# A new order of work units on four engines of a fused scan, attention and expert kernel

**Profile.** One profiled execution on the slowest core, in us unless ns is written; L12 is line 12 of the kernel. 1 busy time (PEld: TensorE's weight loads), 2 busy tenths in 40 slices (PEclk: granted clock), 3 DMA queues, 4 the chain that ended last, 5 costly groups with the idle time before them and its releaser, 6 DMA issues.

```text
span 359.3 us, 4873 instructions; the slowest of 8 cores (355.6 to 359.3 us)
## 1 busy us (share of the span) xinstructions
PE 301.0 (84%) x1758; PEld 221.0 (62%) x1758; DVE 232.6 (65%) x410; ACT 171.0 (48%) x347; POOL 82.2 (23%) x71
## 2 busy tenths in 40 slices
PE   3686785285578985996979989989999999999996
PEld 2564442132255643644756767668779788879996
DVE  2544897999989999989473432556564305566661
ACT  1127789344434434626131135357965131687660
POOL 0160264465546453450020110200000102000000
PEclk9999589969989999897565999978999999999999
DMA  7923459644686982200000000002022200023230
GB/s 182 268 91 54 119 116 116 110 83 110 160 149 159 167 196 57 66 0 1 2 0 2 1 2 0 0 2 88 2 89 68 61 7 1 0 68 112 64 92 25
DMA packets 15652, 25.94 MB, mean 72 GB/s; under 512 B 1864, under 2 KB 12276, under 8 KB 15628
## 3 DMA queue, kind: packets, MB, share of 16 engines
q1 hardware_dynamic: 15628, 25.63, 30.6%
HBM read 25.12 MB, written 0.51 MB: 71 GB/s over the span
## 4 chain that ended last, share of the span: by engine, by line
PE 61%; DVE 21%; ACT 6%; issue 4%; DMA 4%; POOL 2%; SPq 1%; DVEq 0%; ACTq 0%; POOLq 0%
PE P L534 16%; DVE ring L1154 9%; PE P L539 6%; PE P L540 6%; DVE P L1145 5%; PE P L601 5%; PE P L689 3%; PE P L741 3%; DMA bc<-state_rows 2%; PE P L764 2%; PE P L765 2%; PE P L766 2%; ACT pT L774 2%; PE P L742 2%; PE P L743 2%
## 5 line engine op out<-in xcount | busy, mean ns | idle before, releaser
L601 PE MATMUL P<-ring,ident 128*128 128x462 f32 (+1 forms) x128 | 56.1, 568 | 21.9 <-POOL ring L1293 21.7
L1293 POOL TENSOR_TENSOR ring<-ring,bc 128x846 f32<-128x846 f32 x32 | 58.6, 1830 | 69.1 <-DVE P L1145 69.1
L774 ACT ACTIVATE abar<-dt,negA 128x282 f32<-128x282 f32 x96 | 43.5, 520 | 45.0 <-DVE ring L1154 43.1
L1154 DVE TENSOR_TENSOR_SCAN ring<-abar,P 128x852 f32<-128x852 f32 x32 | 61.6, 1926 | 1.6 <-ACT abar L774 0.9
L601 PEld LDWEIGHTS P<-ring,ident 128*128 128x128 f32 x128 | 23.8, 200 | 48.1 <-POOL ring L1293 34.5
L1145 DVE TENSOR_TENSOR P<-zu,bc 128x846 f32<-128x846 f32 x32 | 33.5, 1046 | 4.1 <-DMA bc<-state_rows 1.7
L774 ACT ACTIVATE ge<-P,vec 128x282 f32<-128x282 f32 x48 | 23.4, 505 | 19.4 <-PE P L745 19.2
L1268 POOL TENSOR_TENSOR sm<-sm,half 128x6 f32<-128x6 f32 (+1 forms) x8 | 8.8, 1095 | 89.3 <-DVE sm L964 32.1
L534 PE MATMUL P<-ew,ge 128*128 128x192 f32 (+1 forms) x144 | 25.2, 328 | 0.0
L1257 DVE SCALAR_TENSOR_TENSOR h0n<-P,comb,h0n 128x192 f32<-128x192 f32 (+1 forms) x24 | 9.9, 412 | 20.4 <-PE P L766 11.6
L534 PEld LDWEIGHTS P<-ew,ge 128*128 128x128 f32 (+1 forms) x144 | 20.4, 161 | 3.7 <-issue 1.0
(11 more groups left out here) (190 smaller groups left out, 657.9 us busy)
## 6 DMA issues: line engine op xcount, KB each, us to landing
bc<-state_rows SPq DMA_DIRECT2D x32, 282.0 KB, 5.1
ew<-in_ew SPq DMA_DIRECT2D x6, 768.0 KB, 4.4
ew<-in_ew SPq DMA_DIRECT2D x6, 576.0 KB, 4.0
w_mw<-in_mw SPq DMA_DIRECT2D x1, 768.0 KB
pT<-in_cw SPq DMA_DIRECT2D x2, 288.0 KB, 3.5
w_mw<-in_mw SPq DMA_DIRECT2D x1, 576.0 KB
w_wgf<-in_wgf SPq DMA_DIRECT2D x1, 512.0 KB, 6.9
w_wup<-in_wup SPq DMA_DIRECT2D x1, 512.0 KB, 7.7
```

The lines of the kernel that those rows point to most:

```text
L601: last = mm(P[:, bank + i, 0:MD * GB * (cols.stop - cols.start)], ident[:, :], h[:, :, cols], start=(k == 0), stop=(k == S - 1))
L774: return nc.scalar.activation(out_, in_, func, **kw)
L1154: T.tensor_tensor_scan(ring[:, j % NRING, :], abar[:, j % NABAR, :], bx_in_psum(), 0.0, ALU.mult, ALU.add).then_inc(s_h.sem, 1)
L1293: Q.tensor_tensor(v, v, b_or_c(j, 1), ALU.mult).then_inc(s_hc.sem, 1)
```

**Starting point.**

- time, median of 3 runs: 360.25 us (360.14 to 360.47)
- profiled execution: 361.05 us, its span 359.3 us
- spans of the 8 cores: 355.6 to 359.3 us
- TensorE busy: 301.0 us, 84% of the span
- VectorE busy: 232.6 us, 65%
- ScalarE busy: 171.0 us, 48%
- GpSimd busy: 82.2 us, 23%

**Reference program.**

```python
h = concatenate([patch_embedding(x), txt], axis=1)            # 141 tokens x 192
# 1. selective scan block
z = (hn @ W_in.T) * sigmoid(hn @ W_gate.T)                    # width 384
dt = softplus(dt_in @ W_dt.T + b_dt)
A_bar = exp(dt[..., None] * A);  Bx = (dt * z)[..., None] * Bm # 16 states
h_t = A_bar_t * h_(t-1) + Bx_t                                # recurrence along the tokens
y = sum over states (h * Cm) + D_skip * z
x = residual + y @ W_out.T
x = x + (silu(hf @ W_gate_ffn.T) * (hf @ W_up.T)) @ W_down.T
# 2. attention, 12 heads of width 16, then an MLP of 768
x = x + softmax(q @ k.T / 4) @ v @ out_w.T + out_b
x = x + gelu(x @ mlp_w1 + mlp_b1) @ mlp_w2 + mlp_b2
# 3. four experts, the best two weighted by comb
xm = layernorm(x)
for e in range(4):
    out += comb[..., e:e+1] * (gelu(xm @ exp_w1[e] + exp_b1[e]) @ exp_w2[e] + exp_b2[e])
```

**Modification.** The orders of all four engines are replaced; each still has the same units, and the units of one kind and group keep their sequence. The bank placement follows TensorE's new order. One wait differs: the first expert's read-out of token tile t waits for the bias read-out of tile t, where it waited for that of all three tiles.

```diff
--- before.py
+++ after.py
@@ -151,35 +151,39 @@
 
 ORDER = {
     PE_: in_order(
-        "A.conv B.conv A.tr A.z*3 B.tr A.xp A.dt*3 B.z*3 B.xp A.sum_s B.dt*3 A.sum_s*15 A.wout*3 B.sum_s*3 A.tr "
-        "A.gu*2 B.sum_s A.gu*2 B.sum_s*2 A.dn*3 B.sum_s*3 A.tr A.v*4 A.qp*3 B.sum_s*2 A.qk*7 B.sum_s A.qk*5 "
-        "B.sum_s A.S*2 B.sum_s A.S B.sum_s A.S*2 B.sum_s A.mt A.S A.pl A.S A.S2*4 A.S A.ctx A.mt B.wout A.sum "
-        "A.pl B.wout*2 A.S2*4 A.ctx B.tr A.sum B.gu A.ow*3 B.gu*3 A.tr B.dn*3 A.m1*5 B.tr A.m1 B.qp A.m2 B.qk*4 "
-        "A.m2*2 B.qp*2 B.v*2 B.qk*8 A.tr B.v*2 B.S*4 A.gate B.S A.e1*5 B.mt A.e1 B.pl A.cbt B.S A.e1 B.S2*2 "
-        "A.b2*3 A.e1 B.S2 A.e1 B.S2 B.S A.e1 B.S A.e1 B.ctx B.mt A.e1 B.pl B.sum A.eo B.S2 A.eo B.S2*2 A.eo B.S2 "
-        "A.e1*4 B.ctx A.e1*2 B.sum A.eo*2 B.ow*3 A.eo B.tr A.e1*2 B.m1*6 A.e1 B.m2*3 A.e1*3 A.eo*2 B.tr A.eo*2 "
-        "B.gate B.e1*2 A.eo B.e1*3 A.eo B.cbt B.e1 B.b2*3 B.e1*6 B.eo*4 B.e1*6 B.eo*2 B.e1*6 B.eo*6"),
+        "A.conv B.conv A.tr A.z*3 B.tr A.xp A.dt*3 B.z*3 A.sum_s*3 B.xp A.sum_s B.dt A.sum_s B.dt A.sum_s*2 B.dt "
+        "A.sum_s*9 A.wout*3 B.sum_s*2 A.tr A.gu*2 B.sum_s A.gu*2 B.sum_s*2 A.dn*3 B.sum_s*3 A.tr B.sum_s A.qp A.v "
+        "A.qp A.qk A.qp A.qk*2 B.sum_s A.qk*3 A.v A.qk B.sum_s A.qk*2 A.v A.qk*3 B.sum_s A.S*2 B.sum_s A.S*2 "
+        "B.sum_s A.mt A.v A.S A.pl A.S A.S2*2 A.S*2 A.S2 B.sum_s A.mt A.S2 A.pl A.ctx B.sum_s A.S2 A.sum B.wout*3 "
+        "A.S2*3 A.ctx B.tr A.sum B.gu*4 A.ow*2 B.dn A.ow B.dn A.tr B.dn A.m1*6 B.tr A.m2 B.qp A.m2 B.qk B.qp B.qk "
+        "A.m2 B.qk*2 B.v B.qk*2 B.qp B.qk*2 B.v B.qk B.v B.qk*2 B.v B.qk A.tr B.S*4 A.gate A.e1*2 B.mt A.e1 B.pl "
+        "B.S A.e1*2 B.S2 B.S A.e1 B.S A.cbt B.S B.S2 A.b2 A.e1 A.b2 A.e1 B.mt B.S2*2 A.e1 B.pl B.ctx B.S2 A.b2 "
+        "A.e1 B.S2 A.eo B.S2 A.eo B.S2 B.sum A.eo B.ctx A.e1*2 B.sum A.eo*2 B.ow*2 A.e1 B.ow A.e1 B.tr A.eo "
+        "B.m1*3 A.e1 B.m1 A.e1 B.m1*2 A.e1 B.m2*3 A.e1*2 A.eo A.e1*4 B.tr A.eo*2 A.e1 B.e1 B.gate B.e1 A.eo B.e1 "
+        "A.eo B.e1*2 A.eo B.e1*2 B.cbt B.e1 B.b2 B.e1 B.b2 B.e1 B.b2 B.e1 B.eo B.e1 B.eo*2 B.e1*3 B.eo B.e1 B.eo "
+        "B.e1 B.eo B.e1*5 B.eo B.e1 B.eo B.e1 B.eo*4"),
     ACT_: in_order(
-        "A.tr A.z*3 B.tr A.xp A.dt*3 A.dtend A.setup B.z A.dec B.acc B.z A.dec B.z A.dec B.acc B.xp B.acc A.dec*3 "
-        "B.dt A.dec B.dt*2 A.dec B.dtend A.dec*3 A.setup A.dec*5 B.dec*7 A.tr B.dec A.gu*2 B.dec A.gu B.dec A.gu "
-        "B.dec*3 A.tr B.dec A.v*3 B.dec A.qp*2 A.v A.qp B.dec A.qk*12 A.w1 A.mt A.w1 A.S2*4 A.ctx A.mt A.S2*4 "
-        "A.ctx B.tr B.gu*4 A.tr A.m1*5 B.tr A.m1 B.qp B.qk*4 B.qp*2 B.v*2 B.qk*8 B.v*2 A.tr A.e1*3 A.gate B.mt "
-        "A.e1*4 B.S2*4 A.w1 A.e1 B.ctx B.mt A.e1*4 B.S2*3 A.w1 B.S2 A.e1*4 B.ctx A.e1*2 B.tr A.e1*2 B.m1*6 A.e1*4 "
-        "B.tr B.w2 B.e1*2 B.gate B.e1*4 B.w2 B.e1*6 B.w1*2 B.e1*6 B.w2 B.e1*6 B.w2"),
+        "A.tr A.z*3 B.tr A.xp A.dt*3 A.dtend A.dec B.z A.dec*3 B.z A.dec B.z A.dec*2 B.xp A.dec*2 B.dt A.dec B.dt "
+        "A.dec*2 B.dt A.dec B.acc B.dtend A.dec B.acc*2 A.setup A.dec*2 B.dec A.setup B.dec*5 A.tr A.gu B.dec*2 "
+        "A.gu*3 B.dec*4 A.tr B.dec A.qp*2 A.v B.dec A.qk*2 A.qp A.qk*2 B.dec A.qk*2 A.v A.qk*5 A.v A.qk A.v A.mt "
+        "A.S2*2 B.dec A.S2 A.mt A.S2 A.ctx A.S2*4 A.w1 A.ctx B.tr B.gu*2 A.w1 B.gu*2 A.tr A.m1*6 B.tr B.qp*2 "
+        "B.qk*4 B.v B.qk*2 B.qp B.qk*2 B.v B.qk B.v B.qk*3 B.v A.tr A.e1 B.mt A.e1*2 A.gate B.S2 A.e1*3 B.S2 B.mt "
+        "B.S2*2 A.e1*2 B.ctx A.e1 B.S2*4 A.w1 A.e1 B.ctx A.e1*2 A.w1 A.e1*2 B.tr B.m1*2 A.e1 B.m1*2 A.e1 B.m1*2 "
+        "A.e1*7 B.tr A.e1 B.w2 B.e1*3 B.gate B.e1*8 B.w2 B.w1 B.e1*3 B.w1 B.e1 B.w2 B.e1*8 B.w2 B.e1"),
     DVE_: in_order(
-        "A.conv A.norm A.scale B.conv A.x1 B.norm B.x1 B.scale A.z*3 A.dt*3 A.dtend A.bx B.z A.rec A.bx B.z*2 "
-        "A.rec A.bx A.rec A.bx A.rec A.bx A.rec A.bx A.rec A.bx A.rec A.bx B.dtend A.rec A.bx A.rec A.bx A.rec "
-        "A.bx A.rec A.bx A.rec A.bx A.rec A.bx A.rec A.bx A.rec A.bx A.rec B.bx B.rec B.bx B.rec A.y B.bx A.wout "
-        "B.rec A.wout B.bx A.wout A.norm B.rec A.scale B.bx B.rec B.bx B.rec A.gu*2 B.bx B.rec A.gu B.bx A.gu "
-        "B.rec A.dn B.bx A.dn B.rec A.dn B.bx A.norm B.rec A.scale B.bx A.x3 B.rec B.bx B.rec B.bx B.rec B.bx "
-        "A.qp*3 B.rec B.bx B.rec B.bx B.rec A.S*5 B.y A.S A.pl A.S A.w1*2 A.S B.wout A.sum A.pl B.wout*2 B.norm "
-        "B.scale A.sum B.gu A.ow*3 B.gu*3 B.dn*3 B.norm B.scale B.x3 B.qp A.m2*3 A.norm B.qp*2 A.scale B.S*3 A.xs "
-        "A.gate B.S*2 A.top B.pl B.S A.cbt A.b2*3 B.S*2 A.w1 B.pl B.sum A.eo*3 A.w1 B.sum A.eo*2 B.ow*3 A.eo "
-        "B.m2*3 B.norm B.scale A.eo*3 B.xs A.eo B.w2 B.gate A.eo B.gl*2 B.top B.gl A.eo B.cbt B.gl*2 B.b2 B.gl "
-        "B.b2*2 B.w2 B.gl*5 B.eo B.gl B.eo B.w1 B.eo*2 B.w1 B.gl*5 B.eo B.gl B.eo B.w2 B.gl*5 B.eo B.gl B.eo B.w2 "
-        "B.eo*4"),
+        "A.conv A.norm A.scale B.conv A.x1 B.norm B.x1 B.scale A.z*3 A.dt*3 A.dtend A.bx A.rec B.z A.bx A.rec B.z "
+        "A.bx A.rec A.bx A.rec A.bx A.rec A.bx B.z A.rec A.bx A.rec A.bx A.rec A.bx A.rec A.bx A.rec A.bx A.rec "
+        "A.bx A.rec A.bx A.rec A.bx A.rec B.dtend A.bx A.rec A.bx A.rec B.bx B.rec B.bx A.y B.rec A.wout*2 B.bx "
+        "A.wout A.norm B.rec A.scale B.bx B.rec B.bx B.rec B.bx A.gu B.rec B.bx A.gu B.rec A.gu B.bx A.gu B.rec "
+        "A.dn B.bx A.dn B.rec A.dn A.norm B.bx A.scale B.rec B.bx B.rec A.qp B.bx A.qp B.rec A.qp B.bx B.rec B.bx "
+        "B.rec B.bx A.S*4 B.rec A.S A.pl A.S B.bx A.S*2 B.rec A.pl B.y A.sum B.wout*3 B.norm B.scale A.x3 A.sum "
+        "B.gu*4 A.ow A.w1 A.ow*2 B.dn*3 B.norm A.w1 B.scale B.qp A.m2*2 B.x3 B.qp A.m2 A.norm B.qp A.scale B.S*3 "
+        "A.xs B.S A.gate B.pl B.S A.top B.S*2 A.cbt B.S A.b2 B.pl A.b2 A.eo*2 A.b2 B.sum A.w1 A.eo B.sum A.eo*2 "
+        "B.ow*3 A.eo B.m2 A.w1 B.m2*2 B.norm A.eo B.scale B.xs A.eo*2 B.gate B.w2 B.gl A.eo B.gl*2 B.top A.eo*2 "
+        "B.gl*2 B.cbt B.gl B.b2*2 B.gl B.b2 B.gl*2 B.eo B.w2 B.gl B.w1 B.gl*2 B.eo*3 B.gl B.w1 B.gl B.eo B.w2 "
+        "B.eo B.gl*5 B.eo B.gl*4 B.eo B.w2 B.gl B.eo*4"),
     POOL_: in_order(
-        "A.norm B.norm A.acc A.hc*16 B.hc*3 A.norm A.h0w B.hc*6 A.norm B.hc*7 B.norm B.h0w A.x5 B.norm A.norm "
+        "A.norm B.norm A.acc A.hc*16 B.hc*2 A.norm A.h0w B.hc*6 A.norm B.hc*8 B.norm B.h0w B.norm A.x5 A.norm "
         "A.h1x B.x5 B.norm B.h1x")}
 PLACES = place_banks()
 
@@ -1252,7 +1256,7 @@
                     if x:
                         dve.wait_ge(e_e2.sem, e_e2.at(g, k - NT + 1))
                     else:
-                        dve.wait_ge(e_b2.sem, e_b2.at(g))
+                        dve.wait_ge(e_b2.sem, e_b2.at(g, t + 1))
                     e = (x + 2 * g) % NEXP
                     T.scalar_tensor_tensor(out=acc2[g][0:rows, t, :], in0=P[0:rows, bank, 0:E],
                                            scalar=comb[g][0:rows, t, e:e + 1], in1=acc2[g][0:rows, t, :],
```

**Outcome.** Run time went down by 1.3%.

| | before | after |
|---|---|---|
| median | 360.36 us (360.14 to 361.42, 4 runs) | 356.46 us (356.12 to 357.43, 4 runs) |
| ratio, 95% interval | | 0.9874 (0.9842 to 0.9906) |
| profiled execution, its span | 361.05 us, 359.3 us | 357.43 us, 355.6 us |
| spans of the 8 cores | 355.6 to 359.3 us | 349.6 to 355.6 us |
| TensorE busy (slowest core) | 301.0 us | 301.8 us |

The kernel became 3.9 us faster by the medians. TensorE's busy time stayed; its idle time fell. A comparison on a second chip gave the ratio 0.9867 (0.9822 to 0.9913).

A forecast was written before the change was run, and what follows sets the result against it. VectorE was taken to set the pace until about 157 us, then TensorE. 360.25 - 0.9 - 2.4 - 0.3 = 356.65, put at 357.0 us for start gain lost in broadcast waits; range 353.0 to 360.3 us.

The forecast's parts named there:

- The start: Before the first scan: ScalarE's up-projection weight scaling goes behind the first decays, removing the scan's wait; gain 0.9 us.
- The residual copy: Around the scan-to-attention handover: this 2.46 us copy leaves group A's attention path; part of the handover's 2.4 us.
- The passage to attention: Handover near 150 us: a third to a half of TensorE's 6.0 us idle (140 to 170 us) returns, 2.4 us.
- the last scan ends later: End of the scans: eight score reductions stand ahead, so it ends some 6 us later while TensorE has other work.
- The value products: Group A's attention: spread among query/key units, should remove their 2.4 us wait; part of the handover's 2.4 us, not added.
- The clock: TensorE's slow stretch, 170 to 200 us, costing about 10 us: may move or shorten, either sign; counted gain 0.3 us.
- The tail and the wait for one tile's bias: Kernel's end: expert interleave and per-tile bias wait act where TensorE is already full; counted zero.
- The case for slower: Delayed last scans hold up group B's output projection, TensorE waits for evacuations, slow-clock stretch grows: 362 us; slower 0.19.

**Why the prediction was right in size and direction, and where its reasons failed.**

The prediction said 357.0 us (353.0 to 360.3); 356.46 us was measured. The main cause of the gain is that TensorE stands idle less where the work passes from the scans to the attention, and it is in two parts. First, the new order takes two groups of VectorE instructions out of GpSimd's way, which had held them up for 1.6 and 1.5 us inside the scans. With these two groups alone moved behind the next scan, in the kernel before, the ratio was 0.9948 (0.9921 to 0.9976) and group B's scans ended at 153.2 instead of 156.3 us. Second, the new order puts group A's score reductions ahead of group B's last scans, so that TensorE goes on with scores. TensorE's idle time between 130 and 200 us fell from 11.9 to 7.6 us in the mean of the cores (70 us less the busy 58.1 and 62.4 us). Putting the last two scans first again took the whole gain away (ratio to the kernel before 0.9994), and so did putting the value products in one block again (1.0002), where the change had 0.9867 on that chip; the median core lost 4.1 and 3.0 us. The block shows a condition of the new order and not a gain over the old one: VectorE's part of the query/key work now stands inside the scans, and it waits there for ScalarE unless the value products are spread. In the kernel before VectorE did not wait for ScalarE between 125 and 180 us.

- **The start, 0.9 us for moving the weight scaling: wrong as a cause.** The first scan did start about 1 us earlier. With that move alone, group A's scans ended at 91.5 us as before, and the ratio was 0.9988 (0.9972 to 1.0005). The new order up to the end of group A's scans, with the old one behind it, gave 0.6% and ended these scans at 89.7 us. What the prediction missed there is group B's softplus combination: 2.80 us beside a GpSimd product, 1.15 us without one. With it and the residual copy moved, and the scaling left where it was, group A's scans ended at 89.5 us.
- **The residual copy, counted as 2.46 us of work that leaves group A's path: right to move, wrong in what the 2.46 us were.** It is 0.92 to 0.94 us of work; the remainder was waiting for GpSimd's product to end.
- **The passage to attention, a third to a half of TensorE's 6.0 us of idle time in 140 to 170 us, 2.4 us: right mechanism, somewhat too small.** On the profiled cores the idle time in these 30 us went from 6.0 to 2.4 us, so 3.6 us came back, with the collisions' share in it. That the last scan ends later was also right, by 8.5 us on the median core (156.3 to 164.8 us) where I had said 6; nothing shows that it cost time, as TensorE had group A's scores to do.
- **The value products, whose wait of 2.4 us on TensorE was to go as part of that sum: mis-sized, and put on the wrong engine.** The wait went, and with the block put back it returned with 1.3 us. But in the new order a block of value products costs 4.3 us on the slowest core (357.2 to 361.5 us, means of the runs that enter the ratios), and the largest thing that comes with it is VectorE standing idle for 2.90 and 1.93 us in the middle of the scans.
- **The clock, a gain of 0.3 us: too small to tell.** Each stretch's busy time times one minus its clock, summed over 155 to 200 us, is 12.3 us before and 12.0 us after. The slow stretch came some 15 us earlier (0.87, 0.56, 0.66 became 0.60, 0.73, 0.76) and kept its price; from 140 to 155 us the clock rose from 0.89 to 1.00, 1.3 us of price less. In the comparison on the second chip the mean granted clock of all cores was 0.927 before and 0.928 after, so the gain there does not come from the clock.
- **The tail and the wait for one tile's bias, zero: right.** The new order from group A's MLP on, with this wait and the old order ahead of it, had the ratio 1.001 (0.9985 to 1.0035), and the changed kernel with the old order there 0.9884 beside 0.9867. By the starts of its matmuls at full clock, an expert unit of group A that stands alone between others took 0.85 us on TensorE and 0.66 us among its like; in the time of the whole kernel the finer alternation does not show clear of noise.
- **The case for slower, group B held up by its late scans to 362 us: did not come.** Group B's query/key products started at 215.5 us instead of 219.6 us on the median core.

That the total came within 0.6 us is luck in part: the start was credited with a microsecond that its cause didn't bring, and the collisions with GpSimd, worth about 2 us by the two moves alone, were in no entry. The measured parts do not add up to the whole either: with only the part up to the end of group A's scans new the kernel gained 0.6%, with only the middle (from there to the end of group B's feed-forward) or only the tail (from group A's MLP on) new nothing by the metric, and with all three 1.3%.

What stays open: that middle part alone made the median core 2.8 us faster and the slowest core not at all. In its profiled execution the slowest core had a clock of 0.912, the best 0.959. The clock of the eight cores was also higher in the mean (0.933, before 0.926), and how much of the 2.8 us that makes is not shown. Why the middle part spreads the cores more when front and tail are those of before, no run tells. How the gain of 4 us divides between the two parts of the cause is open as well, since the collisions' half was measured in the old order and the handover's two undoings each took everything in the new one. With TensorE's order the accumulators change their PSUM banks, in the change as in both undoings; no run holds the banks fixed, so what share the placement has is open.

**What to carry to other kernels.**

When one in-order engine sets the pace, look at the length of its instructions beside the same instruction elsewhere, not only at its waits: here one combination took 2.07 us instead of 0.45 us and the profile shows no wait for it. An instruction that waits for another engine belongs in that queue only where the other engine is sure to be done; with two such waits inside the scans the whole gain of a reordering was gone. At a passage from one bound engine to the next, start the consumer's work ahead of the last piece of the producer's, even if this piece ends 8 us later.

**What the runs showed of the hardware.**

GpSimd's product of two SBUF tensors (1.83 us) held up two kinds of VectorE instructions that were issued after it started. The combination of two SBUF tensors (`SCALAR_TENSOR_TENSOR`) took 2.80 instead of 1.15 us for three, and the `TENSOR_SCALAR` copies of fp32 from SBUF 2.46 instead of 0.92 us for three. The first of the three combinations started 0.24 us ahead of GpSimd's product and took its usual 0.45 us; the second took 2.07 us, to 0.3 us behind the end of that product (63.06 to 65.13 us, the product 62.94 to 64.83 us); the third was short again. The scans, with one input in SBUF and one in PSUM, ran beside the same product at their usual 1.93 us. The Trainium skill says on its page "SBUF — State Buffer", section "Who interferes with whom", that a VectorE instruction with two SBUF inputs contends with a GpSimd instruction that reads SBUF, as does one in a two-port mode, and the one that issues first keeps the port for its whole instruction. The trace agrees where GpSimd's product is under way: both kinds stood until it had ended, and the scans did not. That an instruction of VectorE holds up GpSimd in its turn is not seen clearly: the product began while the first combination still ran and took 1.89 us instead of 1.83 us. In which mode the copies ran, no record shows.

The cores of one execution can lie 10 us apart with the same program on data of the same shapes, and their spans go with their granted clock (349.4 us at 0.956, 359.8 us at 0.912). For a kernel on eight cores the metric samples the worst of eight, and a change can be worth 2.8 us on the median core and nothing by the metric.
